# Moving a quarter of the probabilities' low parts to Pool, and the maxima of odd steps from TensorE to VectorE

### Which function is being tuned?

```python
# x: 256 rows of latents, ctx: 4096 rows; 32 query heads, 8 key heads, 128 wide
kv = concatenate([ctx, layernorm(x)])            # 4352 keys
q = rms_norm((layernorm(x) @ Wq) by heads, q_norm_w)
k = rms_norm((kv @ Wk) by heads, k_norm_w); v = (kv @ Wv) by heads
scores = einsum("bhgqd,bhkd->bhgqk", q, k) / sqrt(128)
probs = softmax(scores, axis=-1)                 # float32
x = x + einsum("bhgqk,bhkd->bhgqd", probs, v) by rows @ Wo
```

### What does the change do?

Pool makes the low part of the last 256 of the 1024 columns of each step (a quarter), from the float32 copy that it adds to the sums anyway; VectorE makes the other 768. A new semaphore tells TensorE that Pool's part is there, ahead of the products of the second tile. Pool waits for the high part of a step before it subtracts and then adds; for step 0 the copy is the running sum itself. The negated maxima of the first tile come from a TensorE product in even steps alone, in all units; in odd steps VectorE adds them to both tiles.

```diff
--- before.py
+++ after.py
@@ -923,6 +923,8 @@
 
 
 SUM_AT, SPREAD_AT, SHIFT_AT = (2, 2), (4, 2), (STEPS - 1, 2)
+POOL_LOW = BANK // 2
+PRODUCT_EVERY = 2
 OUT_AT = [(s, 2) for s in (9, 11, 13, 15)]
 OUT_HIGH_AT, OUT_LOW_AT = {5: 0, 7: 1, 9: 2, 11: 3}, {8: 0, 10: 1, 12: 2, 14: 3}
 MAX_PLACES = ([(s, place) for s in range(STEPS - 1) for place in range(3 if s in (6, 8, 10) else 2)])[:MAX_SLOTS]
@@ -1078,6 +1080,7 @@
     s_copy = core.sem("x_probs_copied")
     s_hi = core.sem("x_probs_hi")
     s_lo = core.sem("x_probs_lo")
+    s_plo = core.sem("x_probs_lo_by_pool")
     s_add = core.sem("x_probs_added")
     s_pv = core.sem("x_pv")
     outputs = Outputs(core, s_pv, own)
@@ -1089,7 +1092,7 @@
 
     def by_products(u, s, t):
 
-        return t == 0 and (u == 0 or (s, 2) not in OUT_AT)
+        return t == 0 and s % PRODUCT_EVERY == 0
 
     def adds(u, s):
         return (STEPS - 1) * u + s
@@ -1129,10 +1132,23 @@
 
         @block.gpsimd
         def _(eng):
+            def rest_of_low_probs(u, s):
+
+                n = STEPS * u + s
+                eng.wait_ge(s_hi, n + 1)
+                at = slice(BANK - POOL_LOW, BANK)
+                copy = sums[:, u % 2, 1, at] if s == 0 else copies[:, adds(u, s) % 2, 1, at]
+                eng.tensor_tensor(probs[1][:, n % 3, 1, at], copy, probs[0][:, n % 3, 1, at].bitcast(F32),
+                                  ALU.subtract).then_inc(s_plo, 1)
+
             for u in range(UNITS):
-                for s in range(1, STEPS):
+                for s in range(STEPS):
                     n = STEPS * u + s
-                    eng.wait_ge(s_copy, n + 1)
+                    rest_of_low_probs(u, s)
+                    if s == 0:
+                        continue
+                    if s == 1:
+                        eng.wait_ge(s_plo, n)
                     wait(eng, s_add, adds(u, s) - 1)
                     eng.tensor_tensor(sums[:, u % 2, :, :], sums[:, u % 2, :, :], copies[:, adds(u, s) % 2, :, :],
                                       ALU.add).then_inc(s_add, 1)
@@ -1204,6 +1220,8 @@
                         eng.wait_ge(s_v[0], 16 * (u // 2 + 1))
                     if u % 2 == 0 and s == EARLY:
                         eng.wait_ge(s_v[1], 16 * (u // 2 + 1))
+                else:
+                    eng.wait_ge(s_plo, n + 1)
                 for i, (v, p) in enumerate(PASSES):
                     mm = eng.matmul(ps[:, O_BANK, :], values[:, 2 * s + t, v, :], probs[p][:, n % 3, t, :],
                                     start=(s == 0 and t == 0 and i == 0), stop=(s == STEPS - 1 and t == 1 and i == 2))
@@ -1339,8 +1357,10 @@
             def low_probs(n):
                 eng.wait_ge(s_hi, n + 1)
                 for banks, tiles in pair_parts(n):
-                    ins = eng.tensor_tensor(probs[1][:, n % 3, tiles, :], ps[:, banks, :],
-                                            probs[0][:, n % 3, tiles, :].bitcast(F32), ALU.subtract)
+                    words = BANK * (banks.stop - banks.start) - (POOL_LOW if tiles.stop == 2 else 0)
+                    high, low = (probs[m][:, n % 3, tiles, :].rearrange("p t n -> p (t n)") for m in range(2))
+                    ins = eng.tensor_tensor(low[:, 0:words], ps[:, banks, :].rearrange("p b n -> p (b n)")[:, 0:words],
+                                            high[:, 0:words].bitcast(F32), ALU.subtract)
                 ins.then_inc(s_lo, 1)
 
             for u in range(UNITS):
```

### Where does the old version spend its time?

How to read it: one execution, slowest core, us unless ns; L and a number is a source line. 1 busy time by engine, 2 the same in 40 slices (tenths; PEclk the granted TensorE clock), 3 DMA queues, 4 the chain that set the end, 5 groups by cost and what they waited for, 6 DMA issues and landing times. The chain is left out here.

```text
span 2164.0 us, 25802 instructions
## 1 busy us (share of the span) xinstructions
PE 2109.1 (97%) x9706; PEld 1704.7 (79%) x9706; DVE 1422.6 (66%) x1850; ACT 1167.3 (54%) x1504; POOL 843.3 (39%) x427
## 2 busy tenths in 40 slices
PE   8999999999999999999999999999999999997789
PEld 6888888888888888788888888888888888876467
DVE  5343434575232322299999999999999999855754
ACT  3222222363111111287888788888888887882742
POOL 1111111110000000077776776776777776771010
PEclk9999999999999999999999999999999999998799
DMA  5444444587454444421314022230412313202232
GB/s 176 136 128 134 129 133 131 182 295 264 149 176 139 146 163 139 145 105 66 129 52 173 30 98 98 89 135 30 174 38 79 129 47 127 78 2 78 91 62 98
DMA packets 170361, 258.23 MB, mean 119 GB/s; under 512 B 24049, under 2 KB 130801, under 8 KB 165137
## 3 DMA queue, kind: packets, MB, share of 16 engines
q1 hardware_dynamic: 170256, 256.84, 34.7%
HBM read 176.08 MB, written 80.74 MB: 119 GB/s over the span
## 5 line engine op out<-in xcount | busy, mean ns | idle before, releaser
L1137 POOL TENSOR_TENSOR probs_sums<-probs_sums,probs_copies 128x1024 f32<-128x1024 f32 x256 | 622.2, 2431 | 660.2 <-ACT probs_copies L1271 651.2
L519 PE MATMUL psum<-wkv_part,key_rowsT_part 128*128 128x512 f32 x3264 | 773.1, 395 | 9.7 <-DVE wkv_part L758 9.7
L519 PEld LDWEIGHTS psum<-wkv_part,key_rowsT_part 128*128 128x128 f32 x3264 | 611.8, 188 | 151.1 <-issue 9.5
L1208 PE MATMUL psum<-probs_part,values 128*128 128x512 f32 x1632 | 447.1, 395 | 0.8 <-DVE probs_part L1342 0.8
L189 DVE TENSOR_REDUCE maxima<-psum 128x1 f32<-128x512 f32 (+1 forms) x544 | 367.5, 686 | 61.9 <-PE psum L181 59.6
L1258 ACT ACTIVATE psum<-psum 128x1024 f32<-128x1024 f32 x326 | 278.0, 867 | 181.4 <-DVE psum L1336 181.1
L1208 PEld LDWEIGHTS psum<-probs_part,values 128*128 128x128 f32 x1632 | 304.2, 188 | 70.4 <-issue 7.2
L1185 PE MATMUL psum<-queries,keysT_hi 128*128 128x512 f32 x1088 | 338.3, 392 | 5.1 <-PEq L368 3.2
L1342 DVE TENSOR_TENSOR probs_part<-psum,probs_part 128x1024 fp32r<-128x1024 f32 x326 | 334.0, 1038 | 3.0 <-ACT probs_part L1278 2.6
L1278 ACT ACTIVATE probs_part<-psum 128x1024 fp32r<-128x1024 f32 x326 | 281.5, 885 | 0.0
L1271 ACT ACTIVATE probs_copies<-psum 128x1024 f32<-128x1024 f32 (+1 forms) x307 | 266.1, 884 | 8.2
(11 more groups left out here) (166 smaller groups left out, 1932.8 us busy)
## 6 DMA issues: line engine op xcount, KB each, us to landing
k_scratch<-q_part SPq DMA_DIRECT2D x68, 512.0 KB, 4.4
key_rows<-in_ctxT SPq DMA_DIRECT2D x64, 512.0 KB, 5.5
keysT_hi<-k_scratch SPq DMA_DIRECT2D x8, 2176.0 KB, 11.1
v_scratch<-w_raw SPq DMA_DIRECT2D x17, 1024.0 KB, 5.1
v_scratch<-v_out SPq DMA_DIRECT2D x17, 1024.0 KB, 5.1
values<-v_scratch SPq DMA_DIRECT2D x8, 2048.0 KB, 9.8
wo_raw<-in_Wo SPq DMA_DIRECT2D x16, 1024.0 KB, 8.9
values<-v_scratch SPq DMA_DIRECT2D x7, 2304.0 KB, 8.2
```

Source lines behind the costliest of these rows:

```text
L519: mm = eng.matmul(ps[:, bank + half, :], rowsT[s][:, par, k, :], w_part[m][:, k, half * BANK:(half + 1) * BANK], start=(k == 0 and n == 0) ...
L1137: eng.tensor_tensor(sums[:, u % 2, :, :], sums[:, u % 2, :, :], copies[:, adds(u, s) % 2, :, :], ALU.add).then_inc(s_add, 1)
L1208: mm = eng.matmul(ps[:, O_BANK, :], values[:, 2 * s + t, v, :], probs[p][:, n % 3, t, :], start=(s == 0 and t == 0 and i == 0), stop=(s == ...
```

### How long did it take before?

| | |
|---|---|
| time, median of 3 runs | 2167.4 us (2166.4 to 2168.9) |
| time of the profiled execution | 2165.94 us |
| its span in the profile | 2164.0 us |
| PE busy | 2109.1 us (97%) |
| PEld busy | 1704.7 us (79%) |
| DVE busy | 1422.6 us (66%) |
| ACT busy | 1167.3 us (54%) |
| POOL busy | 843.3 us (39%) |
| granted TensorE clock, mean | 0.989 |

### Did it help?

Slower: a run takes 0.51% more time than it did.

With the change the kernel takes 2177.95 us (median of 5 runs, 2176.66 to 2180.4), beside 2166.76 us for the kernel before on the same chip (2165.9 to 2168.9): a ratio of 1.0051, 95% interval 1.0037 to 1.0066. It is slower by about 11 us, and lies 23 us above the forecast of 2155 us.

What follows compares the result with a forecast made beforehand. TensorE was taken to bound the attention stage, busy 63.96 of 64 us, with VectorE and Pool below it. From 2167.4 us, 15.3 us saved and 3 us of stalls added gave about 2155 us, range 2151 to 2167.

Steps and rivals of the forecast that it cites:

- should stay hidden: Pool's sum, starting about 1 us later after the high parts, was claimed to cost TensorE only a little where Pool's work bunches.
- TensorE saves 68 products of 0.225 us, 15.3 us: Attention stage: 68 fewer products adding negated maxima to the first tile, 15.3 us off the engine that sets the end.
- VectorE's pieces: VectorE's steps: 68 double subtractions add 36 us; 256 fewer low-part columns in 272 steps save 73 us.
- I take off 3 us for stalls on banks that VectorE frees late: TensorE waiting for VectorE's banks, mainly in the step where VectorE also takes the output: 3 us lost.
- Pool at 0.65 us a piece and 57 of 63 us a unit: Pool's 272 subtractions of 256 columns, 0.65 us each: 11 us more a unit, 57 of about 63 us.
- The strongest way to the other side: Longer VectorE odd steps and bunched Pool work delay TensorE 0.25 us in 128 odd steps, 32 us: 2184 us; slower 0.13.

### Why was the prediction wrong?

The main cause of the measured outcome: Pool's added work blocks two VectorE instructions that read two tiles of SBUF, the diagonals of the maxima and of the inverse sums (the identity matrix times four factors per row; each is made once for a unit of two heads, whose 17 steps take two tiles of keys each). They wait until Pool's running instruction ends, and TensorE waits for VectorE. When only the 4-word factor of these diagonals was taken from PSUM instead of SBUF, with the waits that go with it and all else as in the changed kernel, the time fell from 2177.95 to 2158.8 us: 19.2 us, more than the 11 us by which the change is slower. The same edit in the kernel before left it at 2165.93 us beside 2166.88 us. Of the 19.2 us, 12.1 us are the diagonal of the sums, and these need both halves of the change: with Pool's low part alone, without the odd steps in which VectorE adds the maxima to both tiles, both factors from PSUM brought only 6.2 us (2168.0 to 2161.81 us).

The step of the prediction that failed is that Pool's added work "should stay hidden": it was given no cost on VectorE, and there it cost these 19.2 us.

This bears out the Trainium skill, "SBUF — State Buffer", section "Who interferes with whom": a VectorE instruction with two SBUF inputs contends with a GpSimd instruction that reads SBUF, and one with at most one, outside the modes that use both of VectorE's SBUF ports, does not. The traces agree: 1.950 us with two inputs, 0.688 us with one, for the same diagonal beside the same Pool work; before, when VectorE began first, Pool's sum took 2.62 instead of 2.40 us. With the factors from PSUM in the kernel before, Pool's sums take 2.400 us on average, beside 2.432 us.

Point by point:

- TensorE saves 68 products of 0.225 us, 15.3 us. The count was right (9706 to 9638 matmuls), and steps 1, 3 and 5 of a unit did become 0.20 to 0.23 us shorter. But step 4, in which TensorE waits for the bank that VectorE frees late behind the diagonal of the sums, became 0.69 us longer (4.29 to 4.98 us), so that units 2 to 14 took as long as before.
- VectorE's pieces: 0.27 us less for a low part and 0.53 us more for a double subtraction were both measured as reckoned (0.949 and 1.231 us). Its total, 1422.6 to 1419.9 us, was no guide: the 27.3 us of the diagonal of the sums, up from 9.7 us, have grown by waiting that the profile counts as busy.
- "I take off 3 us for stalls on banks that VectorE frees late": too little. With the diagonals out of Pool's way, the odd steps on top of Pool's low part brought 3.0 us of the 15.3 us (2161.81 to 2158.8 us), so about 12 us were given back, above all in steps 7 and 9 (3.40 to 3.58 us, though step 7 has one product fewer, and 4.59 to 4.90 us). There TensorE waits for VectorE's row maximum, which frees the bank for the next one: in step 7 of unit 8 that product starts 0.43 us after the matmul ahead of it, not 0.23 us. Behind the step where VectorE also takes the output, where the loss was expected, it is only 0.09 us (4.33 to 4.42 us). And without Pool's relief the odd steps alone made the kernel slower, 2173.64 us. On the other side the relief was worth 5 us by itself (2166.88 to 2161.81 us), which the sum did not have: it shortened projection steps in which TensorE had been waiting for VectorE (steps 9 and 11, 4.86 to 4.59 us). With the diagonals out of the way the two together gave 2158.8 us, near the forecast 2155 us and within the range, in part because these two errors have opposite signs.
- Pool at 0.65 us a piece and 57 of 63 us a unit: 0.755 us and 57.53 of 64 us were measured. With "should stay hidden" only Pool's own queue was asked after, and whether its results come in time; in units 1 to 14 they do: the trace shows no wait of TensorE for Pool there. What a Pool that hardly pauses does to VectorE was not asked. Worst was the end of unit 0, where one diagonal stood for 7.87 us behind five Pool instructions, TensorE stopped for 6.45 us and then had half its clock for 4.8 us; taking only this diagonal's factor from PSUM brought 7.1 us.
- The last unit has no maxima to make, and there Pool is the slowest engine: two of its steps take 7.36 us instead of 6.56 us. This was not seen, since Pool's load was reckoned as a mean over units; the trace before had it, with Pool busy 25.12 of 26 us in the last unit's steps 8 to 15. Up to its last step unit 15 is 4.0 us longer, and still 2.9 us with the diagonals freed.
- The strongest way to the other side was put at 2184 us, by VectorE's longer odd steps and Pool's bunched work. The time came near it, but for the greater part by another cause: steps 1, 3 and 5 were not held up at all, the odd steps held up TensorE by the 12 us above and not by 32 us, and the 19.2 us could be taken away without changing the work of either engine.

### What carries over to other kernels?

Before work is moved to Pool, look for the VectorE instructions that read two SBUF tiles and for what waits behind them: it is not only Pool's busy share that counts but how long it goes without a pause. Taking one small operand of each from PSUM instead was worth 19.2 us here and changed no work. And a load that fits on average may still not fit in the unit that lacks the bounding engine's work, here the last one.

### What did the hardware show that was not expected?

- A blocked VectorE instruction need not get its turn when the Pool instruction in front of it ends. In the changed kernel every other diagonal that met a Pool instruction ended about 0.55 us after the end of that one; the one at the end of unit 0 was passed over by five Pool instructions in a row (7.87 us), both in the changed kernel and with Pool's low part alone (7.87 us again). In both kernels it had begun about 0.1 us before the running Pool instruction ended; the other diagonals there that had to wait had begun at least 0.7 us before. Whether that decides it stays open.
- The runs with Pool's low part alone lie in two groups, three at 2159.2 to 2161.7 us and seven at 2166.6 to 2171.5 us. The profiled one, 2166.6 us, has the stop of unit 0, and with the factors from PSUM all ten lie at 2159.8 to 2164.6 us. That the faster three lack the stop fits, but they were not profiled.
